# The layer norm of the transformer layers: rows normed by ScalarE instead of VectorE

### What does this kernel compute?

```python
def _layer(x, wqkv, qs, ksc, wo, lg, lb, w1, b1, w2, b2):
    h = shift_token(x)                      # second half of the channels comes from the row before
    q, k, v = jnp.split(h @ wqkv, 3, axis=-1)          # 8 heads of 64
    q, k = rotary_xpos(l2norm(q) * qs, l2norm(k) * ksc)
    o = local_attention(q, k, v)            # windows of 128 rows: own window and the one before
    x = x + o @ wo
    h = shift_token(x)
    mu = h.mean(-1, keepdims=True)
    var = h.var(-1, keepdims=True)
    h = (h - mu) / jnp.sqrt(var + 1e-05) * lg + lb     # the norm that the change touches
    a, g = jnp.split(h @ w1 + b1, 2, axis=-1)
    return x + (a * jax.nn.gelu(g, approximate=False)) @ w2 + b2
```

### What was edited?

ScalarE's list of a tile begins with the norm of tile T-2, as `rstd * x + shift`, two operations of 128x128, ahead of its copies of q and k. VectorE no longer writes the rows; it computes `shift = -mean * rstd`, one element for each row, in the place where it normed. ScalarE waits for that column on a new semaphore; the waits that protect `hn` and `shift` move accordingly.

```diff
--- before.py
+++ after.py
@@ -697,7 +697,7 @@
     oT = sb("oT", [P, IH, P])
     hs = sb("hs", [P, TILES, P])
     stats = sb("stats", [P, 2, 6])
-    mv, ve, rstd = ([sb(f"{n}{i}", [P, 2]) for i in range(2)] for n in ("mv", "ve", "rstd"))
+    mv, ve, rstd, shift = ([sb(f"{n}{i}", [P, 2]) for i in range(2)] for n in ("mv", "ve", "rstd", "shift"))
     hn = sb("hn", [P, CH])
     hnT = sb("hnT", [P, 2, CT, SEQ], F32R)
     hnT32 = sb("hnT32", [P, CT, P])
@@ -753,6 +753,7 @@
     s_sh = [sem(f"shifted{i}") for i in range(TILES)]
     s_st = sem("ln_stats")
     s_rs = sem("ln_rstd")
+    s_lsh = sem("ln_shift")
     s_hn = sem("ln_normed")
     s_F = sem("F")
     s_Fg = sem("F_gate")
@@ -986,6 +987,14 @@
                                                     bias=W2["ln_b"][:, ct:ct + 1], scale=W2["ln_g"][:, ct:ct + 1])
             last.then_inc(s_hTe, 1)
 
+        def layernorm(t, p, w2_, par2):
+
+            act.wait_ge(s_lsh, t + 1)
+            need(act, s_hT, t + 3)
+            for dst, src in ((hn[:, 0:P], x2[par2][:, w2_, 0:P]), (hn[:, P:CH], hs[:, w2_])):
+                last = nc.scalar.activation(dst, src, ACT.Identity, bias=shift[p][:, 0:1], scale=rstd[p][:, 0:1])
+            last.then_inc(s_hn, 1)
+
         def squares(t):
             act.wait_ge(s_q, t + 1)
             need(act, s_ss, 2 * t - 1)
@@ -1028,6 +1037,8 @@
                 T = TILES * n + w_
                 p = w_ % 2
                 live, feed = tile_exists(T), seq_exists(n - 1)
+                if tile_exists(T - 2):
+                    layernorm(T - 2, p, (w_ - 2) % TILES, par if w_ >= 2 else 1 - par)
                 if live:
                     act.wait_ge(s_qkT, 2 * T + 1)
                     nc.scalar.activation(qT[:, HIGH], X[0][:].rearrange("p (b q) -> p b q", q=P), ACT.Copy).then_inc(s_qkTe, 1)
@@ -1177,14 +1188,10 @@
                 p = w_ % 2
                 live, feed = tile_exists(T), seq_exists(n - 1)
                 if tile_exists(T - 2):
-                    n2, w2_ = back(n, w_, 2)
-                    p2 = par if w_ >= 2 else 1 - par
                     dve.wait_ge(s_rs, T - 1)
-                    need(dve, s_hT, T + 1)
-                    nc.vector.tensor_scalar(hn[:, 0:P], x2[p2][:, w2_, 0:P], mv[p][:, 0:1], rstd[p][:, 0:1],
-                                            ALU.subtract, ALU.mult)
-                    nc.vector.tensor_scalar(hn[:, P:CH], hs[:, w2_], mv[p][:, 0:1], rstd[p][:, 0:1],
-                                            ALU.subtract, ALU.mult).then_inc(s_hn, 1)
+                    need(dve, s_hn, T - 3)
+                    nc.vector.tensor_scalar(shift[p][:, 0:1], mv[p][:, 0:1], rstd[p][:, 0:1], -1.0,
+                                            ALU.mult, ALU.mult).then_inc(s_lsh, 1)
                 if live:
                     low_qkT(T, 0, p)
                 if live:
```

### Where does the old version spend its time?

How to read it: one execution, slowest core, us unless ns; L and a number is a source line. 1 busy time by engine, 2 the same in 40 slices (tenths; PEclk the granted TensorE clock), 3 DMA queues, 4 the chain that set the end, 5 groups by cost and what they waited for, 6 DMA issues and landing times.

```text
span 4839.1 us, 98965 instructions
## 1 busy us (share of the span) xinstructions
PE 4498.9 (93%) x36992; PEld 3533.5 (73%) x36992; DVE 3325.2 (69%) x5999; ACT 2595.3 (54%) x5984; POOL 2307.6 (48%) x1654
## 2 busy tenths in 40 slices
PE   5999999999999986999999999999999999999998
PEld 3555555555555555888888888888888888888887
DVE  3787878888887884666666666666666666666665
ACT  2443443444444434666666666666666666666664
POOL 3777777777777772333333333333333333333332
PEclk8999999999999997999999999999999999999999
DMA  4344433333344401000000000000000000000000
GB/s 77 45 55 56 58 47 45 46 49 46 45 53 54 58 12 55 11 19 13 19 16 13 19 16 13 20 15 24 17 23 20 19 25 20 19 21 22 21 19 25
DMA packets 128895, 151.35 MB, mean 31 GB/s; under 512 B 16959, under 2 KB 94614, under 8 KB 128406
## 3 DMA queue, kind: packets, MB, share of 16 engines
q1 hardware_dynamic: 128406, 144.63, 17.2%
HBM read 43.93 MB, written 25.17 MB: 14 GB/s over the span
## 4 chain that ended last, share of the span: by engine, by line
PE 38%; issue 9%; DVE 8%; ACT 3%; POOL 3%; SPq 0%; DMA 0%; DVEq 0%; POOLq 0%; ACTq 0%
PE b_X L1326 8%; PE b_M L1371 7%; PE b_F L1397 6%; PE b_M L1449 4%; PE b_F L1476 3%; PE b_S L1351 3%; PE b_S L1360 2%; ACT b_p L1085 2%; PE b_S L1342 2%; PE b_M L1440 1%; DVE b_hn L1184 1%; POOL b_rn L917 1%; PE b_X L1308 1%; DVE b_ss L1111 1%; DVE b_mx L1132 1%
## 5 line engine op out<-in xcount | busy, mean ns | idle before, releaser
L300 ACT ACTIVATE a_p<-a_S 128x512 f32<-128x512 f32 x1024 | 528.8, 603 | 858.3 <-PE a_S L467 858.3
L343 DVE TENSOR_REDUCE a_nm<-a_S 128x128 fp32r<-128x2048 f32 x256 | 585.9, 2289 | 295.1 <-PE a_S L457 295.1
L230 POOL TENSOR_TENSOR a_z<-a_p 128x1024 f32<-128x1024 f32 x256 | 602.4, 2353 | 192.9 <-ACT a_p L300 191.0
L1085 ACT ACTIVATE b_p<-b_S,b_nb,b_rn 128x256 f32<-128x256 f32 (+1 forms) x1024 | 536.7, 534 | 222.7 <-DVE b_nb L1135 221.9
L1326 PE MATMUL b_X<-b_wqkv,b_hT 128*128 128x512 f32 x2304 | 651.4, 418 | 1.3 <-DVE b_hT L1159 1.3
L1397 PE MATMUL b_F<-b_hnT,b_w 128*114 128x256 f32 (+1 forms) x4608 | 628.7, 285 | 10.6 <-issue 10.6
L1397 PEld LDWEIGHTS b_F<-b_hnT,b_w 128*114 128x114 f32 (+1 forms) x4608 | 572.4, 177 | 25.2 <-issue 11.9
L910 POOL TENSOR_TENSOR b_t<-b_t 128x512 f32<-128x512 f32 x128 | 165.4, 1292 | 830.7 <-DVE b_t L1109 830.7
L1326 PEld LDWEIGHTS b_X<-b_wqkv,b_hT 128*128 128x128 f32 x2304 | 419.1, 191 | 85.1 <-DVE b_hT L1159 1.7
L1144 DVE TENSOR_SCALAR b_a<-b_F,w_b 114x256 f32<-114x256 f32 (+1 forms) x384 | 184.0, 479 | 431.6 <-ACT b_g L1006 431.6
L238 POOL TENSOR_TENSOR a_p<-a_p,a_zi 128x512 f32<-128x512 f32 x256 | 328.7, 1284 | 307.3 <-DVE a_zi L356 307.3
(11 more groups left out here) (137 smaller groups left out, 8598.4 us busy)
## 6 DMA issues: line engine op xcount, KB each, us to landing
a_q<-a_parts SPq DMA_DIRECT2D x128, 256.0 KB, 10.1
a_k<-a_parts SPq DMA_DIRECT2D x128, 256.0 KB, 15.6
a_x<-in_x SPq DMA_DIRECT2D x16, 512.0 KB, 3.8
x_after_heads<-a_n SPq DMA_DIRECT2D x64, 128.0 KB, 1.7
b_x<-x_after_heads SPq DMA_DIRECT2D x16, 512.0 KB, 4.0
x_after_layer<-b_xo SPq DMA_DIRECT2D x32, 256.0 KB, 2.2
b_x<-x_after_layer SPq DMA_DIRECT2D x16, 512.0 KB, 3.9
b_x<-x_after_heads SPq DMA_DIRECT2D x32, 256.0 KB, 2.9
```

The source lines that it names most:

```text
L230: nc.gpsimd.tensor_tensor(z8[:], e[:, 0:8], e[:, 8:16], ALU.add).then_inc(s_zt, 1)
L300: nc.scalar.activation(probs[u % NE][:, hs], S[:, hs], ACT.Exp, scale=HDIM ** -0.5).then_inc(s_exp, 1)
L343: nc.vector.tensor_reduce(out=negmax[u % 2][:], in_=S[:].rearrange("p h q -> p q h"), axis=AX.X, op=ALU.max, negate=True).then_inc(s_nm, 1)
L1085: last = nc.scalar.activation(probs[hf][:, i, keys(w_)], SB[:, i, keys(w_)], ACT.Exp, bias=nb[hf][:, i:i + 1], scale=rn[w_ % 2][:, h:h + 1 ...
```

### How fast was the old version?

| what | before |
|---|---|
| median of three runs | 4840.17 us |
| profiled execution, its time | 4840.9 us |
| profiled execution, its span | 4839.1 us |
| TensorE busy (PE) | 4498.9 us, 93% |
| VectorE busy (DVE) | 3325.2 us, 69% |
| ScalarE busy (ACT) | 2595.3 us, 54% |
| GpSimd busy (POOL) | 2307.6 us, 48% |

### Faster or slower?

The edit hardly moved the run time (-0.46%).

The changed kernel takes 4816.65 us, the median of six runs (4813.48 to 4824.77), beside 4839.48 us before (six runs): the ratio is 0.9954, with a 95% interval of 0.9941 to 0.9966. It is 22.8 us faster, of which the forecast, 4821 us, had 18 to 19.

A forecast was written before the change was run, and what follows sets the result against it. TensorE was taken to set the pace in the layers, standing still for normed rows in every second tile. Fourth tiles' 19 us, the only gain taken, gave 4821 us, 8 times in 10 between 4796 and 4852.

The forecast's parts named there:

- The shift, a column of one element per row: VectorE's shift in place of its norm halves: 0.21 us even beside GpSimd's product, as in the head stage.
- ScalarE norms both halves: ScalarE's norm at 0.38 us per half: rows ready about 1.1 us after the reciprocal root instead of 2.0.
- The fourth tiles of a sequence: TensorE's earlier rows are kept here: 32 tiles x 0.6 to 0.85 us, 19 to 27 us, 19 taken.
- The second tiles: Second tile of a sequence: TensorE reaches the projection waiting for hT, evacuated as late as before, so the gain is lost.
- The first and third tiles: The two other tiles of a sequence: ScalarE runs 0.76 us later, into slack of about that size.
- The way to the other side: ScalarE's work delays hT and projection 0.2 us in 96 tiles, fourth tiles keep nothing: 4859 us; slower 0.17.

### Why was the prediction right?

The main cause of the gain is that TensorE's normed rows no longer wait for a VectorE operation that stands behind GpSimd. In every second tile GpSimd began its 1.55 us gating product 0.08 us ahead of VectorE's first norm half, which then took 1.56 us; TensorE waited 46.1 us in 54 such places between 2200 and 4700 us, and 15.2 us in the changed kernel. With the product alone moved behind the norm, and the norm left on VectorE, that operation took 0.34 us and the kernel 4781.43 us instead of 4840.51: the collision is shown as the cause, by a run that takes no work off VectorE. In the trace of before, all 61 first norm halves that started inside a product ended about 0.08 us behind its end; with the operation put back behind the shift, 0.2 to 0.3 us into the product, it was again 0.08 us. The Trainium skill, "SBUF — State Buffer", section "SBUF: two separate sides", says that VectorE and GpSimd share a pair of ports that one of them holds for a whole instruction while the other is fully blocked, where VectorE's operation runs in a 2-port performance mode or reads two inputs from SBUF, and that ScalarE never waits there. The traces agree in these numbers: 1.56 us behind a product of 1.55 us, 0.34 us without one, and 0.48 to 0.49 us for ScalarE's norm halves beside it. The ports themselves, and the mode in which the operation ran, are shown by no run here.

Point by point:

- *The shift, a column of one element per row, costs 0.21 us even beside GpSimd.* Right: 208 to 217 ns in 110 cases between 2200 and 4700 us, the product running beside it in half of them. It rested on one row of the head stage, where the same operation ran inside another product.
- *ScalarE norms both halves in about 0.76 us, so the rows are ready about 1.1 us after the reciprocal root instead of 2.0.* Nearly: the two starts lie 0.40 us apart and the second takes 0.48, 0.88 in all; TensorE had the rows 1.17 us after VectorE's start instead of 2.03. An estimate from the Trainium skill, "ScalarE: Activation LUTs", section "What ACT_TABLE_LOAD costs", is 186 + 0.833 x 128 + 2 x 93 = 479 ns for one activation with scale and bias from columns, and about 93 ns of overlap between two; measured were medians of 480 and 493 ns.
- *The fourth tiles of a sequence gain 0.6 to 0.85 us each, 19 to 27 us in all, 19 taken.* Right, and slightly low for the second layer: 0.70 us in the first layer, 0.89 in the second, 16 x (0.70 + 0.89) = 25.4 us. Taking the lower end was 6 us too little for this term. That the total of 22.8 us lies so near the forecast's 18 to 19 is in part luck: the sum did not have the 3.8 us that the second tiles added, nor the 3.6 us that first tiles behind a turn of the loop gave back, nor a remainder behind the last tile that was 3.1 us longer in the trace.
- *The second tiles gain nothing, since the projection there waits for hT, the transposed input of the next tile, which ScalarE evacuates from its bank behind its copies of q and k.* Right in kind, 0.12 us of gain were left: ScalarE's evacuation ended 5.47 and 6.09 us into the tile (first and second layer), before it was 5.57 and 6.17. With the copies put ahead of the norm in those tiles it ended at 4.97 and 5.42, and they became another 0.50 and 0.69 us shorter though the rows came no earlier; with the norm left on VectorE and the product out of the way, they became 0.73 and 1.35 us shorter than before the change. ScalarE's list, and not the norm, held them.
- *The first and third tiles take ScalarE's extra time in their slack.* Right by the medians, where no kind of them changed by more than 0.03 us. Not so in the four first tiles of the first layer behind a turn of the loop, where VectorE stood idle for 2.7 to 2.9 us before its first instruction: TensorE waited 0.58 to 0.78 us there for rows that it had had in time, and they became 0.8 to 1.0 us longer, 3.6 us in all. The prediction had no term for them.
- *The way to the other side, hT 0.2 us late in 96 tiles, 4859 us.* Its first half came: in first and third tiles ScalarE's evacuation ended 0.3 us later (5.11 us into a first tile instead of 4.83). It cost nothing, since VectorE, whose subtraction stands between, took hT up at 5.50 us as before (5.51), and TensorE's projection starts there within 0.03 us of where it did.

That the gain is VectorE's smaller load is a rival that explains little of it. With the norm run on VectorE as well, its result unused, in second and fourth tiles alone the kernel took 4821.41 us, in the others alone 4816.48, beside 4819.10 for the changed kernel. With it in all tiles it took 4828.70 us in an earlier series, though its trace shows each kind of tile at the changed kernel's length by the medians. Where those 12 us went is open, and so is whether load on VectorE has a part in them. That trace, of the fastest run, shows longer waits of VectorE for its first instruction at four turns of the loop (3.78 to 4.38 us) and one spell of lower granted clock; two first tiles behind them were 1.3 and 4.3 us longer.

### What carries over to other kernels?

When an operation of VectorE takes in some tiles as long as the GpSimd operation that began just ahead of it, read the two starts and ends side by side: it may be waiting, not working. First ask whether GpSimd's work can come a little later; one wait added to GpSimd's list was worth 59 us here, while moving the norm to another engine was worth 23. Most of the difference, 16 x (0.61 + 1.23) = 29 us, lies in the second tiles of a sequence, where the moved norm filled the list of ScalarE, which the next hand-over needed. What a tile gains is set by the next-latest arrival: in the second tiles the rows came 0.7 us (first layer) and 0.8 us (second layer) earlier, and all but 0.12 us of it was lost again before the projection, which needs hT.

### What did the hardware show that was not expected?

A VectorE operation on one element per row (the shift, 128x1, SBUF to SBUF) is not held up by GpSimd's product, 0.21 us with it or without, while the same kind of operation on 128x128 is, 1.32 us on average with it and 0.34 without. VectorE's subtraction that reads PSUM (128x512) isn't held up either: 676 to 685 ns in 111 cases, with the product beside it or not.
